# Expert layer of an attention and mixture-of-experts kernel: blocks of 256 rows become slots of 128 rows, and the padding is written by another engine

**Profile.** One profiled execution on the slowest core, in us unless ns is written; L12 is line 12 of the kernel. 1 busy time (PEld: TensorE's weight loads), 2 busy tenths in 40 slices (PEclk: granted clock), 3 DMA queues, 4 the chain that ended last, 5 costly groups with the idle time before them and its releaser, 6 DMA issues.

```text
span 1646.2 us, 35463 instructions
## 1 busy us (share of the span) xinstructions
PE 1428.6 (87%) x11711; PEld 975.1 (59%) x11711; DVE 1160.5 (70%) x3461; ACT 1096.5 (67%) x2960; POOL 692.9 (42%) x1218
## 2 busy tenths in 40 slices
PE   3486999999999999999999999999999763499998
PEld 2354565656565565656565655656565443499997
DVE  1464879898898989898988989898977552133333
ACT  1253787878787878878787778788787341255554
POOL 2113333445354544454553535444452432155555
PEclk9995999999999999999999999999999676699999
DMA  3000000000000000000000000000000005687774
GB/s 81 13 8 12 14 14 8 21 14 27 8 27 14 26 8 26 13 21 20 14 27 8 27 14 26 8 21 2 21 24 5 14 14 188 204 249 232 227 232 129
DMA packets 65811, 84.69 MB, mean 51 GB/s; under 512 B 18250, under 2 KB 35334, under 8 KB 65632
## 3 DMA queue, kind: packets, MB, share of 16 engines
q1 hardware_dynamic: 58720, 69.69, 14.2%
q0 software_dynamic: 6912, 12.75, 2.2%
HBM read 61.95 MB, written 24.10 MB: 52 GB/s over the span
## 4 chain that ended last, share of the span: by engine, by line
PE 46%; DVE 26%; ACT 13%; issue 9%; SPq 3%; POOL 2%; DMA 1%; DVEq 0%; POOLq 0%; ACTq 0%
PE psS L1223 18%; PE psA L1223 11%; DVE nm L1069 8%; PE psT L1455 7%; DVE wc L1154 4%; ACT pt L753 4%; PE psO L1223 3%; PE psX L1223 3%; ACT pr L766 2%; DVE sd L1074 2%; ACT pa L843 1%; ACT pr L762 1%; PE psX L1489 1%; DVE bst L928 1%; PE psX L1251 1%
## 5 line engine op out<-in xcount | busy, mean ns | idle before, releaser
L753 ACT ACTIVATE pt<-psT 128x1024 f32<-128x1024 f32 (+1 forms) x256 | 263.9, 1031 | 193.2 <-PE psT L1455 192.5
L1069 DVE TENSOR_REDUCE nm<-psS 128x4 f32<-128x512 f32 (+1 forms) x512 | 341.8, 668 | 71.9 <-PE psS L1223 70.8
L1223 PE MATMUL psS<-km,qg 32*128 32x512 f32 (+1 forms) x1024 | 295.0, 652 | 6.3 <-DVE sd L1074 4.6
L766 ACT ACTIVATE pr<-psS,nm 128x128 f32<-128x128 f32 (+1 forms) x1024 | 291.3, 382 | 0.0
L1455 PE MATMUL psT<-ident,pr 128*128 128x128 f32 (+1 forms) x2048 | 274.7, 279 | 0.0
L1455 PEld LDWEIGHTS psT<-ident,pr 128*128 128x128 f32 (+1 forms) x2048 | 238.1, 142 | 10.5 <-issue 7.5
L555 POOL TENSOR_TENSOR minus<-zerot,mv 128x1 f32<-128x1 f32 x128 | 34.7, 271 | 438.3 <-DVE mv L931 438.3
L695 POOL DMA_INDIRECT out_x<-res,where x120 | 116.5, 971 | 162.3 <-DVE res L1215 117.4
L762 ACT ACTIVATE pr<-sd 128x512 f32<-128x512 f32 (+1 forms) x256 | 159.7, 624 | 36.3 <-DVE sd L1074 34.9
L1074 DVE TENSOR_TENSOR sd<-psS,nm 128x512 f32<-128x512 f32 (+1 forms) x256 | 172.7, 675 | 8.8
L1223 PE MATMUL psO<-pt,vz 128*32 128x128 f32 (+1 forms) x4096 | 167.8, 282 | 0.2 <-ACT pt L753 0.2
(11 more groups left out here) (229 smaller groups left out, 2624.8 us busy)
## 6 DMA issues: line engine op xcount, KB each, us to landing
we<-in_experts SPq DMA_DIRECT2D x120, 257.0 KB, 3.3
rw<-sorted_rows SPq DMA_DIRECT2D x60, 260.0 KB, 2.9
sorted_rows<-empty SPq DMA_DIRECT2D x29, 260.0 KB, 2.4
X<-in_x SPq DMA_DIRECT2D x16, 256.0 KB, 2.8
ctx_in<-in_ctx SPq DMA_DIRECT2D x16, 240.0 KB, 3.1
msk_in<-in_mask SPq DMA_DIRECT2D x16, 240.0 KB, 2.7
out_x<-res,where POOLq DMA_INDIRECT x120
sorted_rows<-RW,dest POOLq DMA_INDIRECT x64, 2.6
```

The source lines that it names most:

```text
L753: nc.scalar.activation(pt[n % 2][0:nk], psT[0:nk].rearrange("p a (h t) -> p (a h) t", t=P), ACT.Copy).then_inc(pt_s, 1)
L766: last = nc.scalar.activation(pr[n % 2][:, 4 + r, 0:nk], score_bank(w, n, 1)[:, r * P0[w]:r * P0[w] + nk], ACT.Exp, bias=nm[w][:, n // 2, ...
L1069: nc.vector.tensor_reduce(m, src, AX_X, ALU.max, negate=True).then_inc(nm_s, 1)
L1223: return nc.tensor.matmul(out, lhsT, rhs, start=start, stop=stop, **kw)
```

**Timings so far.**

| | before |
|---|---|
| median of 3 runs | 1648.75 us (1646.56 to 1651.9) |
| the profiled execution's own time | 1648.25 us |
| its span in the profile | 1646.2 us |
| PE busy (share of the span) | 1428.6 us (87%) |
| DVE busy | 1160.5 us (70%) |
| ACT busy | 1096.5 us (67%) |
| GpSimd (POOL) busy | 692.9 us (42%) |
| DMA moved | 84.69 MB, mean 51 GB/s |
| TensorE, busy 1320 to 1400 us | 39.88 of 80 us, granted clock 0.69 |
| TensorE, busy 1400 to 1500 us | 79.04 of 100 us, granted clock 0.87, DMA share 0.73 |
| TensorE, busy 1500 to 1600 us | 99.97 of 100 us, granted clock 1.00, DMA share 0.78 |

**Computes.**

```python
# x: 64 x 128 tokens of 128 channels; ctx: 64 x 120 keys
x = x + L0_xattn(ctx, ctx, layernorm(x))           # one-head cross attention
x = x + L0_ffn(layernorm(x))                       # 16-head attention, projections mixed from 4 experts
x = x + L1_xattn(layernorm(x), ctx, mask)          # 16-head masked cross attention
x = x + L1_ffn(layernorm(x))                       # 8 experts, top 2 of each token

def L1_ffn(x):                                     # 8192 tokens
    logits = x @ router_w.T
    topk_logits, topk_idx = top_k(logits, 2)
    probs = softmax(topk_logits)
    combine = zeros.at[token, topk_idx].add(probs) # 8192 x 8
    hmid = gelu(einsum('th,efh->etf', x, w1) + b1) # 8 experts, 256 hidden
    y = einsum('etf,ehf->eth', hmid, w2) + b2
    return einsum('eth,te->th', y, combine)
```

**Change tried.** Work is cut in slots of 128 rows. `FULLS` = 64 slots come from the table (whole slots of 128 rows; entries beyond the last whole slot point to an empty dummy slot), and 28 fixed slots, one per pair, take the last part of each pair's area. All 64 table slots come first (`LEAD` = 64), then the 28 fixed ones. A table slot loads both experts' weights in one DMA, from an array that holds them per pair; the fixed slots use weights of all 8 experts that are loaded once, into buffers that the attention has left. Padding is written by 28 indirect scatters of 128 rows each, issued by GpSimd: 14 ahead of the loop, 14 in its first turns. The copy behind the transpose moves from ScalarE to VectorE, the output layer runs three turns behind the transpose where it ran two behind, row buffers go from 5 to 8, result buffers from 3 to 4, and each slot's result is one scatter.

```diff
-BLK = 256
+BLK = 128
-ROWS = 5
+ROWS = 8
 SETS = 4
+STORES = 4
+LEAD = 64
...
+    FULLS = B * TOK // BLK
+    PART_CELLS = [e * E1 + f for e in range(E1) for f in range(e)]
+    work = [(True, s) for s in range(LEAD)]
+    for p in range(PAIRS):
+        work.append((False, p))
+        rest_of = FULLS - LEAD
+        work += [(True, LEAD + s) for s in range(rest_of * p // PAIRS, rest_of * (p + 1) // PAIRS)]
+    BLOCKS = len(work)
+    EARLY = PAIRS // 2
+    place_of = {s: i for i, (full, s) in enumerate(work) if full}
...
+        kept = [t[:].rearrange("p (e h) k -> p e (h k)", e=2) for t in (*pr, *pt)]
...
 # SyncE
-            def load_block(i):
-                row, high, low = (sp.value_load(tab_i[0:1, k, i:i + 1], min_val=0, max_val=most)
-                                  for k, most in enumerate((DUMMY, E1 - 1, E1 - 1)))
-                if i >= ROWS:
-                    sp.wait_ge(by_s, i - ROWS + 1)
-                sp.dma_start(rw[i % ROWS][:], block_at(row)).then_inc(row_in[i % ROWS], 16)
-                if i >= SETS:
-                    sp.wait_ge(by_p, 2 * (i - SETS + 1))
-                for k, e in enumerate((high, low)):
-                    sp.dma_start(we[i % SETS][k][:], d["experts"][bass.ds(e, 1), :, :]
-                                 .rearrange("o p c -> p (o c)")).then_inc(we_in[i % SETS], 16)
+            def load_slot(i, full, s):
+                if full:
+                    row = sp.value_load(tab_i[0:1, 0, s:s + 1], min_val=0, max_val=DUMMY)
+                    pair = sp.value_load(tab_i[0:1, 1, s:s + 1], min_val=0, max_val=PAIRS - 1)
+                else:
+                    cell = PART_CELLS[s]
+                    row = sp.value_load(part_at[0:1, cell:cell + 1], min_val=0, max_val=DUMMY - BLK)
+                    sp.wait_ge(pad_d[s // EARLY], 16 * EARLY)
                 if i >= ROWS:
                     sp.wait_ge(by_s, i - ROWS + 1)
+                sp.dma_start(rw[i % ROWS][:], slot_at(row)).then_inc(row_in[i % ROWS], 16)
+                if full:
+                    if s >= SETS:
+                        sp.wait_ge(by_p, place_of[s - SETS] + 1)
+                    sp.dma_start(we[s % SETS][:].rearrange("p k c -> p (k c)"), d["pairw"][bass.ds(pair, 1), :, :]
+                                 .rearrange("o p c -> p (o c)")).then_inc(we_in[s % SETS], 16)
...
-            for i in range(SETS):
-                load_block(i)
-            for e in range(E1):
-                for f in range(e):
-                    row = sp.value_load(fill_at[0:1, e * E1 + f:e * E1 + f + 1], min_val=0, max_val=DUMMY - BLK)
-                    sp.dma_start(block_at(row), empty[:]).then_inc(filled, 16)
-            sp.wait_ge(filled, 16 * (PAIRS + 1))
-            for i in range(SETS, BLOCKS):
-                load_block(i)
+            for i, (full, s) in enumerate(work):
+                load_slot(i, full, s)
...
 # GpSimd
+            def pad(p):
+                cell = PART_CELLS[p]
+                nc.gpsimd.indirect_dma_start(
+                    sorted_rows[:, :], bass.IndirectOffsetOnAxis(ap=fill_to[:, cell:cell + 1], axis=0),
+                    empty[:, :], None, bounds_check=DUMMY - 1, oob_is_err=False).then_inc(pad_d[p // EARLY], 16)
+
+            gp.wait_ge(fin_s, 2)
+            for p in range(EARLY):
+                pad(p)
             for i in range(BLOCKS):
+                if EARLY + i < PAIRS:
+                    pad(EARLY + i)
                 gp.wait_ge(by_s, i + 1)
                 gp.wait_ge(at_out, i + 1)
...
 # VectorE
+            def turned(i):
+                dve.wait_ge(bx_p, i + 1)
+                if i >= 2:
+                    dve.wait_ge(bh_p, i - 1)
+                nc.vector.tensor_copy(xt[i % 2][:], x_bank[i % 2][:, 0:P]).then_inc(bx_s, 1)
...
+            for i in range(BLOCKS + 3):
+                if i < BLOCKS:
+                    turned(i)
+                if i >= 3:
+                    combine(i - 3)
...
 # TensorE
-            for i in range(BLOCKS + 2):
+            for i in range(BLOCKS + 3):
                 if i < BLOCKS:
                     turn(i)
                 if 1 <= i < BLOCKS + 1:
-                    hidden(i - 1)
-                if i >= 2:
-                    outputs(i - 2)
+                    hidden(i - 1, *work[i - 1])
+                if i >= 3:
+                    outputs(i - 3, *work[i - 3])
```

More of the change, by code:

```diff
@@ L169, in build @@
         pre_f = sb("pre_f", [P, P])
-        rest = sb("rest", [P, P])
-        celltab = sb("celltab", [P, 3, P])
-        blk = sb("blk", [P, 3])
+        cellpart = sb("cellpart", [P, CELLS])
+        celltab = sb("celltab", [P, 2, CELLS])
+        blk = sb("blk", [P, 1])
+        mo_b1 = sb("mo_b1", [P, E1, FC])
         mo_b2 = sb("mo_b2", [P, GROUP, P])
@@ L267, in build @@
         rows_done = sb("rows_done", [P, 1])
[L269 to L280, removed]
@@ L281, in build @@
-        tred = sb("tred", [P, 4])
-        trow = sb("trow", [P, 1])
[L283 to L290, removed]
@@ L291, in build @@
-        res = [sb(f"res{i}", [P, 2, P]) for i in range(3)]
-        where = [sb(f"where{i}", [P, 2], U32) for i in range(3)]
+        empty = sb("empty", [P, WIDE])
+        cnt_i = sb("cnt_i", [P, 1 + CELLS], I32)
+        nb_i = sb("nb_i", [P, 1 + CELLS], I32)
+        nbf = sb("nbf", [P, 1 + CELLS])
+        fill_to = sb("fill_to", [P, CELLS], U32)
+        part_at = sb("part_at", [1, CELLS], I32)
+        nbb = km[1][0:CELLS, 0, 0, :]
+        ge = km[1][:, 0, 1:3, 0:CELLS]
+        first = km[1][:, 0, 3, 0:CELLS]
@@ new lines, in build @@
+        tprod = km[1][:, 1, 0:3, 0:CELLS]
+        at_cell = tprod[:, 2, :]
+        from_first = km[1][:, 1, 3, 0:CELLS]
+        tred = sb("tred", [P, 3])
+        trow = sb("trow", [P, 1])
+        tab = sb("tab", [P, 2])
+        tab_i = sb("tab_i", [1, 2, P], I32)
+        rw = [sb(f"rw{i}", [P, WIDE]) for i in range(ROWS)]
+        we = [sb(f"we{i}", [P, 2, HID + FC * P + FC]) for i in range(SETS)]
+        kept = [t[:].rearrange("p (e h) k -> p e (h k)", e=2) for t in (*pr, *pt)]
+        xt = [sb(f"xt{i}", [P, P]) for i in range(2)]
@@ L295, in build @@
+        hid = [km[0][:, i].rearrange("p (k f) t -> p k f t", k=2) for i in range(3)]
+        tmp = [km[1][:, 3, i, :] for i in range(2)]
+        res = [sb(f"res{i}", [P, P]) for i in range(STORES)]
+        where = [sb(f"where{i}", [P, 1], U32) for i in range(STORES)]
         psS = [ctx.enter_context(nc.psum_tensor(f"psS{i}", [P, 512], F32)) for i in range(BANKS)]
@@ L309, in build, with expert, first_bias @@
         x_bank = (psX, psO)
-        h_bank = (psS[0], psS[1])
-        y_bank = (psS[2], psA)
+        h_bank = psS
+        y_bank = (psT[:, 0, :], psT[:, 1, :])
+        def expert(full, s, k):
+            if full:
+                return we[s % SETS][:, k, :]
+            e = divmod(PART_CELLS[s], E1)[k]
+            return kept[e // 2][:, e % 2, :]
+        def first_bias(full, s, k, f):
+            if full:
+                return we[s % SETS][:, k, HID + FC * P + f:HID + FC * P + f + 1]
+            e = divmod(PART_CELLS[s], E1)[k]
+            return mo_b1[:, e, f:f + 1]
         consts = sem("consts")
@@ L411, in build @@
         filled = sem("filled")
+        kept_in = sem("kept_in")
+        pad_d = [sem(f"pad_d{i}") for i in range(2)]
         row_in = [sem(f"row_in{i}") for i in range(ROWS)]
@@ L421, in build @@
         at_out = sem("at_out")
-        out_d = [sem(f"out_d{i}") for i in range(3)]
+        out_d = [sem(f"out_d{i}") for i in range(STORES)]
         block = ctx.enter_context(nc.Block())
@@ L429, in build @@
                  (ff_bg2, "ff_bg2"), (ff_wo, "ff_wo"), (xb_w, "xb_w"), (xb_b, "xb_b"), (mo_r, "mo_r"),
-                 (pre, "pre"), (cellbase, "cellbase"), (inc, "inc"), (rest, "rest"), (pre_f, "pre_f"), (celltab, "celltab"), (blk, "blk"),
-                 (idrow, "idrow")]
+                 (pre, "pre"), (cellbase, "cellbase"), (inc, "inc"), (cellpart, "cellpart"), (pre_f, "pre_f"), (celltab, "celltab"),
+                 (blk, "blk"), (idrow, "idrow"), (mo_b1, "mo_b1")]
         ALL_CONSTS = 16 * (len(LOADS) + len(PARTS))
@@ L483, in _, with slot_at @@
             next_mask(NG - 2)
-            def block_at(row):
-                return sorted_rows[bass.ds(row, BLK), :].rearrange("(p t) c -> p t c", t=2)
-            sp.dma_start(block_at(DUMMY), empty[:]).then_inc(filled, 16)
-            def load_block(i):
-                row, high, low = (sp.value_load(tab_i[0:1, k, i:i + 1], min_val=0, max_val=most)
-                                  for k, most in enumerate((DUMMY, E1 - 1, E1 - 1)))
+            def slot_at(row):
+                return sorted_rows[bass.ds(row, BLK), :]
@@ new lines, in _ @@
+            sp.dma_start(slot_at(DUMMY), empty[:]).then_inc(filled, 16)
+            def load_slot(i, full, s):
+                if full:
+                    row = sp.value_load(tab_i[0:1, 0, s:s + 1], min_val=0, max_val=DUMMY)
```

(163 more changed lines are left out.)

2 lines of the change are left out of this document (1 added, 1 removed).

**Outcome.** Change in run time: +2.7%.

The changed kernel takes 1691.30 us (median of 4 runs, 1685.36 to 1699.48) against 1647.65 us before: ratio 1.0267, 95% interval 1.0213 to 1.0321. It is slower; 1630 us, with 1597 to 1662, had been predicted. The profiled execution took 1685.36 us.

The account below looks back on a forecast made before the run. Weight-set latency was to bound the table slots, with SyncE close behind. First rows at about 1373, four slots 9 us, 60 x 2.9 = 174, 28 fixed slots 62, pipeline and last store about 12: 1630 us, range 1597 to 1662.

Parts of the forecast that it names:

- 2.9 were forecast: Table slots: two cost 3.8 us from wait to use plus 1.95 us on TensorE, so 2.9 us each.
- the hole of about 30 us in the load queue: SyncE queue between loads of blocks 3 and 4: 28 padding fills of 30.58 us leave it, about 30 us go.
- only one turn lies between request and use of a weight set: Table slots: outputs trail by three turns, leaving one turn where it was two, so 202 us for 92 slots isn't expected.
- SyncE needs about 2.2 us per table slot for its own instructions: Load queue, close behind as a bound: a load with two value reads instead of three costs about 2.2 us.
- 3.8 us from wait to use: Table slots: estimated time from the wait for a free weight set to its use, counted once per two slots.
- 1.95 us of TensorE work: Table slots: 16 TensorE passes of 128x128, 0.122 us each, added once per two slots.
- the landing: Table-slot loads: 2.7 to 4.9 us read for half as many bytes; a landing near 4.9 us gives 1660 us.
- the new gaps lower the granted clock: Table slots: passes take twice as long, 4.4 us per slot, 282 us not 183, kernel near 1730 us; slower overall 0.19.
- The rest of the sum: Expert stage: first rows about 1373; four slots 9 us; 28 fixed slots 62 us; pipeline and last store about 12.

**Why the prediction was wrong.**

**Main cause.** The table slots take 3.89 us each where 2.9 were forecast, 58 us over 59 slots, and with them the kernel takes 1691 us against 1648. Each slot hangs on a chain of latencies: the output pass frees one of four weight sets, SyncE asks for that set's weights and, only behind them, for the rows of the next slot, the rows land, TensorE transposes them and does a hidden and an output pass. Two extra weight sets alone, with every byte and instruction kept, took the kernel from 1691.3 to 1596.4 us and the pace from 3.89 to 2.33 us per slot; that shows it. So does taking back the third turn between transpose and output layer, and that alone: 1622.0 us. The DMA engines were not the limit: their busy share was 0.64 in the changed kernel and 0.96 with six sets.

**Right: the hole of about 30 us in the load queue goes.** It had come from 28 fills of padding that SyncE issued between two loads. It is gone, and in the list of waits from 1380 to 1608 us no engine waits for the padding that GpSimd now writes. With six weight sets, smaller slots and padding on GpSimd together give 3.4% less than before.

**Right in kind: with the outputs three turns behind, only one turn lies between request and use of a weight set, so latency would set the pace.** This was the step that kept me from forecasting 1600 us.

**Right: SyncE needs about 2.2 us per table slot for its own instructions.** With six sets, where it hardly waits, 31 of 59 steps between weight requests are 2.16 to 2.20 us. In the changed kernel this bound does not act, since SyncE waits for weight sets for 96.0 of 228 us.

**Wrong: "3.8 us from wait to use", with the weights as what is waited for.** This is the step that failed. What TensorE waited for was the row load. SyncE's queue is in order: the rows of slot s+1 stand behind the wait for the set of slot s, so eight row buffers never ran more than a slot ahead. Measured in a quiet piece, from the freed set to the transpose: 1504.19 to 1508.92, 4.7 us (0.14 until the weights' issue, 1.65 until the rows' issue, 2.9 until they land). Over the whole stage it is 5.1 us: 7.77 for two slots without TensorE's 2.64. So this term was short by 1.3 us per two slots. With rows requested three slots earlier the kernel took 1649.9 us and 3.12 us per slot; there the weights are what TensorE waits for, as the sum had assumed, and their landing takes 3.94 us on the chain. The sum fitted a kernel whose rows run ahead; the diff showed that they don't.

**Undersized: "1.95 us of TensorE work" for two slots.** It measured 2.64 us on the chain, the other 0.7 us of the miss. The 1.95 us are sixteen passes at full clock and leave out the transpose; with it a piece at full clock has 2.14 us (0.33 + 0.90 + 0.91). The rest, 0.5 us, is the clock below.

**Large enough: the landing.** For half of a slot's weights 2.7 to 4.9 us had been read, and the 3.8 us from wait to use were nearly all meant for it. The rows landed in 3.25 us on the chain. The missing time lies ahead of the landing, in the 1.8 us between the freed set and the rows' request. A part of the landing is itself time behind the weights, 514 KB that went out 1.65 us earlier: with the second expert's half of them left out, rows landed in 2.2 us (median) instead of 3.0 and the kernel took 1655.1 us.

**Half right: the new gaps lower the granted clock.** This was my way to 1730 us, with passes twice as long throughout. The stretch of table slots ran at a mean granted clock of 0.90, full level (2.4 GHz) in part and half of it (1.2 GHz) in part, where the kernel before had 0.99 without gaps. It came as an addition to the chain: 0.5 us per two slots, about 15 us over the stage (59/2 x 0.5, an estimate from the chain's shares). That gaps alone bring it is not shown: with the rows requested three slots ahead TensorE stood still for 57 of 184 us and its mean clock was 1.00.

**The rest of the sum**, by the profile, from the first rows in TensorE: start 7 us earlier than in the sum (2.5 us of it from the smaller table work, 10.71 to 8.21 us from the cast of the block counts to the first row request; the rest is attention that ended sooner in that execution: in the five variants' profiles the first row request came 5 to 11 us later); first slots until the fifth weight request 13.7 in place of 9; the table slots up to the last weight request 229 in place of 174 (59 measured, 60 in the sum); 28 fixed slots 53 in place of 62; pipeline, last stores and tail 22 in place of 12. 1630 - 7 + 5 + 55 - 9 + 10 = 1684, the profiled span.

**Open: 8 us at the end.** In the kernel before, the span ends 2.5 us after GpSimd's last store issue, in the changed one 10.4 us, with nothing in the profile between. With the last four table slots, which hold no rows, moved behind the fixed ones it stayed at 10.4 us. Its cause was not found.

**What to carry to other kernels.**

When smaller tiles halve the work per turn, a buffer count that covered a load's latency in turns may no longer: before, two turns of 3.73 us lay between a set's release and its use, now one, which takes 1.9 us where nothing waits. Count the lookahead in microseconds: from the wait that frees the buffer, through everything the same queue issues behind that wait, to the first use. Put loads that need no such wait ahead of it in the queue; else deep buffers for them are worth nothing.

**What the runs showed of the hardware.**

The landing of a small load depended on what was issued ahead of it on the same queue. 130 KB of rows took 2.1 us (median) in the fixed slots of the changed kernel, where no weight load runs; over all 92 row loads of a kernel it was 2.2 us where weight loads of 257 KB run beside, 3.0 us with 514 KB in the changed kernel, and 3.6 us with six sets, where the DMA engines have a busy share of 0.96. The Trainium skill, page "DMA: Bandwidth & Descriptors", section "Anatomy of one DMA — SWDGE (gpsimd) path", gives a fixed 2.0 us plus bytes at 436 GB/s per DMA, fitted on GpSimd's path; SyncE issues the row loads here. By that fit, as an estimate, the rows need 2.3 us. The 2.1 and 2.2 us come near it; the 3.0 us lies above it, and the run with half of the weights' bytes shows that the weight load ahead makes the difference. The same page of the Trainium skill states under "Queues, rings and completion order" that each DMA engine takes the descriptors of a ring in order, which fits.

TensorE's clock had two levels in the table slots of the changed kernel: the eight passes of a layer took 0.91 us at the full one and 1.72 us at the half one.

With six weight sets the engines moved 329 GB/s at a share of 0.96, in loads of 1,040 and 4,112 bytes per row. In that run SyncE needed 2.16 to 2.20 us for two table reads, a row request and a weight request. Either can be the next bound of this kernel, which stands at 2.33 us per slot against TensorE's 1.90.
